# Other slots for VectorE's side work, and GpSimd's copy of rows in eight pieces, in the second layer of a fused two-layer kernel

## The diff under test

The choice of experts, the sigmoids, the moments and norm of the rows, two parts of the picking, both reciprocals, the first keys and the three chunks of second values get other slots. The copy of rows is issued as eight copies of 256 columns where it was one of 2048 with a broadcast source. The scatters wait for other counts of exponentials.

```diff
 ORDER_C = [
-    (1, "post", "va1", "dve"), (1, "own", "v11", "act"), (2, "post", "wo", "dve"), (2, "own", "v10", "act"),
-    (2, "pre", "k0", "dve"), (4, "own", "v12", "act"), (4, "pre", "k2", "dve"), (5, "post", "lnT", "act"),
+    (1, "post", "va1", "dve"), (2, "own", "v11", "act"), (2, "post", "wo", "dve"), (2, "own", "v12", "act"),
+    (3, "pre", "k0", "dve"), (4, "own", "v10", "act"), (4, "pre", "k2", "dve"), (5, "post", "lnT", "act"),
     (5, "pre", "k4", "dve"), (6, "pre", "k1", "act"), (6, "pre", "k3", "dve"), (7, "own", "r0", "act"),
     (8, "post", "router", "dve"), (9, "pre", "k5", "act"), (9, "pre", "xT", "dve"), (10, "own", "va0", "dve"),
     (11, "post", "shared_up", "act"), (11, "pre", "k7", "dve"), (11, "pre", "q0", "act"), (12, "pre", "v00", "dve"),
@@
-                parts_y = [(3, moments_y), (4, norm_y), (10, choose), (10, sigmoids), (11, weigh),
-                           (12, shared_silu), (13, lambda p: pick(p, range(2, 6))), (15, lambda p: pick(p, range(0, 2))), (15, lambda p: pick(p, range(6, 8))), (15, place_end)]
+                parts_y = [(2, moments_y), (3, norm_y), (9, choose), (11, sigmoids), (11, weigh),
+                           (12, shared_silu), (13, lambda p: pick(p, range(0, 2))), (14, lambda p: pick(p, range(2, 6))), (14, lambda p: pick(p, range(6, 8))), (15, place_end)]
@@
                 def inverses(i, par, n):
-                    for v, at in enumerate((4, 13)):
+                    for v, at in enumerate((6, 11)):
                         if n == at:
                             inverse(i, par, v)
@@
                     pool.wait_ge(y_normed, p + 1)
                     wait(pool, scattered, 16 * TOP_K * p)
-                    nc.gpsimd.tensor_copy(rows[:, :, 0:D], x1ln[:].unsqueeze(1).to_broadcast([NQ, TOP_K, D])).then_inc(kept_rows, 1)
+                    for k in range(TOP_K):
+                        mv = nc.gpsimd.tensor_copy(rows[:, k, 0:D], x1ln[:])
+                    mv.then_inc(kept_rows, 1)
@@
                 def spaced(p, k):
 
-                    pool.wait_ge(exped, H * (p + 2) + 5 + 3 * k // 4)
+                    pool.wait_ge(exped, H * (p + 2) + 4 + 4 * k // 4)
```

## The program it belongs to

```python
# x: (32, 112, 256), ctx_512: (32, 375, 128); 16 heads of 64
qh, kh, vh = heads(layernorm(x) @ Wq), heads(ctx @ Wk), heads(ctx @ Wv)
x = x + tanh(g_xattn[1]) * (softmax(qh @ kh.T / 8) @ vh @ Wo + bo)
# mixture of experts: 64 experts, 8 for each of the 3584 rows, and a shared one
xf = layernorm(x)
shared = silu(xf @ Ws_up) @ Ws_down
aff = xf @ centroids.T
_, idx = top_k(aff + expert_biases, 8)
w = sigmoid(take(aff, idx)); w = w / (sum(w) + 1e-8)
routed = sum over the 8 chosen e of w_e * silu(xf @ W_up[e]) @ W_down[e]
x = x + tanh(g_ffn[1]) * (shared + routed)
```

## Baseline

| | |
|---|---|
| median of 3 runs | 2479.35 us (2479.06 to 2480.36) |
| the profiled execution's own time | 2483.43 us |
| its span in the profile | 2481.7 us |
| busy over the span: PE, DVE, ACT, POOL | 95%, 64%, 62%, 29% |
| granted TensorE clock from 1000 to 1900 us | 1.00 |
| DVE busy from 1000 to 1900 us | 624.72 us |
| ACT busy from 1000 to 1900 us | 532.62 us |
| GpSimd's copy of rows, L1889 | 31 times, 1892 ns each, first at 874.9 us, last at 2008.5 us |

### One profiled run, no edit

How to read it: one execution, slowest core, us unless ns; L and a number is a source line. 1 busy time by engine, 2 the same in 40 slices (tenths; PEclk the granted TensorE clock), 3 DMA queues, 4 the chain that set the end, 5 groups by cost and what they waited for, 6 DMA issues and landing times. The chain is left out here.

```text
span 2481.7 us, 62583 instructions
## 1 busy us (share of the span) xinstructions
PE 2349.7 (95%) x19886; PEld 1800.8 (73%) x19887; DVE 1600.3 (64%) x4876; ACT 1550.4 (62%) x4718; POOL 728.9 (29%) x870
## 2 busy tenths in 40 slices
PE   7999999999998999999999999999999969999996
PEld 5788788778776566766666666666666648888885
DVE  4777777777774466766766767767767753343338
ACT  2777777777774456556555565555655636777770
POOL 2000000000000023232232232232332346777771
PEclk8999999999999899999999999999999979999999
DMA  5111111111111401111111111111111166777779
GB/s 160 40 43 47 45 42 47 46 41 47 48 35 40 133 28 42 37 43 41 38 43 39 40 43 39 40 43 37 42 43 36 33 181 188 216 218 212 210 264 379
DMA packets 145294, 210.11 MB, mean 85 GB/s; under 512 B 23976, under 2 KB 108506, under 8 KB 145026
## 3 DMA queue, kind: packets, MB, share of 16 engines
q1 hardware_dynamic: 114322, 139.92, 19.0%
q0 software_dynamic: 26544, 60.21, 7.3%
q10 hardware_dynamic: 4160, 6.55, 0.7%
HBM read 118.21 MB, written 96.75 MB: 87 GB/s over the span
## 5 line engine op out<-in xcount | busy, mean ns | idle before, releaser
L1459 ACT ACTIVATE wup<-bank,nmax 112x375 f32<-112x375 f32 x512 | 294.7, 586 | 89.7 <-DVE nmax L1571 88.5
L766 ACT ACTIVATE prob<-bank,nmax 112x375 f32<-112x375 f32 x512 | 291.8, 579 | 66.5 <-DVE nmax L844 62.5
L844 DVE TENSOR_REDUCE nmax<-bank 112x1 f32<-112x375 f32 x512 | 255.0, 540 | 68.6 <-PE bank L588 68.6
L1571 DVE TENSOR_REDUCE nmax<-bank 112x1 f32<-112x375 f32 x512 | 255.3, 541 | 17.2 <-PE bank L1254 17.2
L1910 POOL DMA_INDIRECT expert_rows<-rows,ids x248 | 237.2, 957 | 78.7 <-issue 50.1
L1326 PE MATMUL bank<-wv,wup 128*128 128x512 f32 (+1 forms) x384 | 202.1, 622 | 23.5 <-DVE wup L1643 22.8
L1487 ACT COPY wup<-bank 128x512 f32<-128x512 f32 (+1 forms) x160 | 95.2, 595 | 205.1 <-PE bank L1326 205.1
L1877 POOL TENSOR_TENSOR stats<-stats,neg_half 112x1 f32<-112x1 f32 x64 | 35.7, 557 | 621.8 <-DVE stats L1602 621.8
L1020 POOL TENSOR_TENSOR stats<-stats,neg_half 112x1 f32<-112x1 f32 x64 | 35.1, 548 | 618.9 <-DVE stats L874 614.9
L1465 ACT COPY pT<-bank 128x336 f32<-128x336 f32 x512 | 202.2, 454 | 15.8 <-PE bank L1261 13.8
L1261 PEld LDWEIGHTS bank<-ident,wup 112*128 112x128 f32 x1536 | 166.0, 142 | 62.2 <-issue 40.2
(11 more groups left out here) (284 smaller groups left out, 5233.7 us busy)
## 6 DMA issues: line engine op xcount, KB each, us to landing
xr<-expert_rows SPq DMA_DIRECT2D x274, 129.0 KB
wup<-expert_results SPq DMA_DIRECT2D x14, 1024.0 KB, 18.0
wdn<-expert_results SPq DMA_DIRECT2D x14, 1024.0 KB, 20.5
wdn<-in_L_ffn_W_down_dram SPq DMA_DIRECT2D x8, 1024.0 KB, 12.0
expert_rows<-nowhere SPq DMA_DIRECT2D x56, 129.0 KB, 2.9
x_and_h_in<-stage SPq DMA_DIRECT2D x32, 224.0 KB, 2.4
xt<-x_and_h_in SPq DMA_DIRECT2D x32, 224.0 KB, 2.8
context_turned<-ctxT SPq DMA_DIRECT2D x32, 187.5 KB, 2.3
```

The lines of the kernel that those rows point to most:

```text
L766: nc.scalar.activation(prob[:, n % RING, :NK], s_bank[r][:NQ, :NK], ACT.Exp, bias=nmax[:, r:r + 1], accum_out=rsum[:, par, h:h + 1]).then_ ...
L844: nc.vector.tensor_reduce(nmax[:, r:r + 1], s_bank[r][:NQ, :NK], AX, ALU.max, negate=True).then_inc(maxed, 1)
L1459: nc.scalar.activation(prob[:, n % RING, :NK], s_bank[r][:NQ, :NK], ACT.Exp, bias=nmax[:, r:r + 1], accum_out=rsum[:, par, n:n + 1]).then_ ...
L1571: nc.vector.tensor_reduce(nmax[:, r:r + 1], s_bank[r][:NQ, :NK], AX, ALU.max, negate=True).then_inc(maxed, 1)
```

## Forecast, written ahead of the run

TensorE was taken to set the second layer's pace, busy 879.73 of 900 us. At most 25 us gained, less 3 us for small new waits: 2479.35 - 22 = 2457 us, range 2450 to 2474.

## On the chip

The edit saved 1.3% of the run time.

| | before | after |
|---|---|---|
| median | 2479.86 us (2479.06 to 2484.04, 4 runs) | 2449.64 us (2446.78 to 2451.94, 4 runs) |
| ratio | | 0.9874, 95% interval 0.9857 to 0.9891 |
| span in the profile | 2481.7 us | 2447.4 us |
| PE busy, 1000 to 1900 us | 879.73 us | 899.04 us |
| first and last start of the second layer's scores (L1254) | 824.3 and 2000.4 us | 822.3 and 1967.5 us |

The change made the kernel 1.3% faster, 30.2 us by the medians. The two profiled executions lie 34.3 us apart (that of the kernel before was one of its slower ones, 2483.43 us). Most of it lies in the second layer's loop: from the first to the last scores it took 2000.4 - 824.3 = 1176.1 us and takes 1967.5 - 822.3 = 1145.2 us, 30.9 us less.

What follows compares the result with a forecast made beforehand.

Steps and rivals of the forecast that it cites:

- The cause: Second layer's loop: the first value chunk waits 0.80 us for VectorE's k7 copy; a VectorE-GpSimd clash loses 1.2 us.
- two halves: Router's chain: choice earlier, sigmoids and weights behind the k7 copy; GpSimd's copy: eight pieces let VectorE in. No separate sizes.
- the sum: Second layer's wait before the first value chunk: at most 0.80 us x 31 sequences = 25 us gained.
- The second term: Second layer's slots: 3 us taken off for small new waits (v11 and v12 in one slot, later maxima after v00).
- The other moves: Remaining slot changes in the second layer: work shifts between neighbouring slots where PE has no wait; no size given.
- The way in which it could have ended slower: Back-to-back pieces shut VectorE out at the reciprocals' spread; later values wait for ScalarE: net 0.3 us/sequence lost, 2489 us; slower 0.07.
- the quarter of a microsecond: GpSimd's copy in eight pieces: VectorE gets in after about a quarter of a microsecond, against most of 1.89 us before.

## Review

### Why the prediction was right in its cause and short in its size

The forecast was 2457 us with a range from 2450 to 2474 us; measured were 2449.64 us, 0.4 us below the range.

The cause was right. TensorE sets the pace of the second layer, and all that it had left to lose was one stop in each sequence: the first value chunk waited for VectorE to copy key pair 7 out of its bank. VectorE came late because the router's chain stood ahead of that copy and one operation of the chain was held by GpSimd's long copy of rows (in 19 of 24 sequences the two-input one that ends the choice, in four a later one). In the changed kernel that operation takes 0.22 us in place of 1.46 us, the stop is gone, and TensorE is busy for 899.04 of 900 us, where it had been busy for 879.73. That is the main cause of the gain: the second layer from first to last scores is 30.9 us shorter, and the time from the last projection to the end is 460.7 us as before. The kernel before has one sequence in 24 in which GpSimd's copy came after the chain; there the operation took 0.22 us and TensorE did not stop.

The clash was measured by taking one thing at a time. With GpSimd's copy in eight pieces and nothing else changed the kernel took 2453.41 us; with only the chain moved, 2449.33 us; with both, 2448.02 us; all beside 2481.21 us for the kernel before. The forecast spoke of two halves, as if both were at work. In fact either is enough, since each by itself brings the key copy to its end before the queries ahead of the values are done, or (with the pieces alone) at most 0.18 us too late, and beyond that next to nothing is left to win: a sequence took 36.50 us with the pieces alone, 36.44 us with the chain alone and 36.43 us with the whole change.

The step that failed is the sum: "at most 0.80 us x 31 sequences = 25 us". The 0.80 us were the idle time that the profile records at a stop, 19.2 us over 24 stops. It was called a ceiling, and it was not one. When TensorE doesn't stop, the values start 0.16 us before the recorded end of the queries ahead of them; when it stops, that overlap is lost as well and isn't recorded, and from the values' start to the next group it took 0.06 us more. So a stop cost its record and 0.22 us, 1.02 us where the sum had 0.80. The count was a little too high: the profile of the kernel before has 28 stops, not 31, with 22.8 us on record, and with 0.22 us for each they come to 29 us, where the loop became 30.9 us shorter. By starts, with the sequence that had no stop in the mean, a sequence took 37.40 us and takes 36.43 us: 0.97 us, and 31 x 0.97 = 30 us, which is what was measured. Three unread operations on VectorE in the changed kernel made the stop again, with a recorded wait of 0.31 us, and the sequence got 0.57 us longer, to 37.00 us; in the kernel before and three more versions, with 0.23 to 1.34 us on record for a sequence, it got longer by 0.21 to 0.28 us more than the record. The Trainium skill, page "TensorE: Matmul & The Clock Gate", section "Step-by-step: what each phase is for", says that the end of one matmul overlaps the beginning of the next in a stream, and that a lone one cannot hide it. The traces agree in kind: the next group starts 0.16 us before the recorded end of the one before.

The second term, 3 us taken off for new small waits, was also wrong: there were none; the profile has no wait of a matmul between 1000 and 1900 us. Without it and with 0.80 us the forecast would have been 2455 us, and the price of a stop alone is what was missing: with 0.97 us and without the 3 us it would have been 2449 us.

"The other moves shift work between neighbouring slots where PE has no wait" was said too easily, and came out right only because the other parts had made room. The second reciprocals in slot 11, alone, made the kernel slower, 2499.7 us beside 2481.02, for they stand ahead of the key copy. With all new slots but those of the chain, and the copy of rows in one piece, it took 2467.53 us beside 2481.21: there the reciprocals' loss and a gain nobody had forecast meet. The gain is that the first keys' copy no longer stands between the projection and the moments, so that GpSimd's copy of rows starts 1.5 us sooner and is over when the chain's operation begins. First keys and norm moved, and nothing else, gave 2455.04 us beside 2482.16; the norm moved without the keys gave nothing, 2480.35 us beside 2481.02.

The way in which it could have ended slower did not happen: the pieces do not shut VectorE out. With the pieces alone the same operation of the chain took 0.29 us on average, though it ran amid them, and the most that any operation of the chain was held, in the sequence that was looked at, was 0.21 us (0.43 in place of 0.22). A piece takes 0.42 us on average, not the quarter of a microsecond that the forecast gave it, and eight of them 2.99 us in place of 1.89 us.

Not tried were the first keys moved without the norm, the new slots of the second values and of the picks, and the new scatter counts, each by itself. With chain and pieces in place, all of the other slots together changed the time by less than can be measured.

### What to carry to other kernels

When one engine is busy nearly all the time, look for the few places where it stops, and price each by the distance between starts with and without the stop, not by the idle column alone: here a stop with 0.80 us on record cost 1.02 us. Look then not only at the operation that is waited for, but at what its engine does ahead of it in program order, and at any of those operations that takes many times what its like takes elsewhere (1.46 against 0.23 us). Where several cures would each free the same wait, their gains don't add up; the simplest, here two entries of a table or one copy cut up, brings all or nearly all, and what is moved into the room that it made should be checked against how much there is (1.55 us fitted here, 2.27 us did not).

### What the runs showed of the hardware

GpSimd's copy, SBUF to SBUF, holds some of VectorE's operations and not others. In the kernel before, MAX8 (0.22 us), MATCH_REPLACE8 (0.21 us, its eight values loaded by an instruction of their own) and the oT product with one input in PSUM (0.62 to 0.63 us) ran during or across the copy at their usual speed; the TENSOR_TENSOR with both inputs in SBUF waited for its end (1.46 us in place of 0.23, ending 0.08 us behind the copy), and so, where the copy met them, did the SCALAR_TENSOR_TENSOR, also with two inputs in SBUF (up to 1.89 us in place of 0.22), and the TENSOR_SCALAR (up to 1.79 us in place of 0.20; up to 1.47 us when the chain is moved). In two versions with the copy in one piece it also held the spread of the reciprocals, a COPY with a broadcast input: up to 1.31 us in one and once 1.95 us in the other, in place of 0.43. The Trainium skill, page "SBUF — State Buffer", section "Who interferes with whom", has this as a rule: the port pair that the two engines share is an exclusive lock, a VectorE operation with two SBUF inputs contends for it with a GpSimd operation that reads SBUF, and for one in a mode that uses both port pairs the first to issue has it for the whole instruction. The traces agree: both kinds of two-input operation waited for the end of the copy. That the TENSOR_SCALAR and the COPY were in such a mode is not in the traces; they were held the same way. The runs with pieces show the use of "for the whole instruction": cut up, the copy held VectorE's operations by about 0.3 us at most (the spread of the reciprocals up to 0.70 us in place of 0.43).

The cut has a price on GpSimd: eight copies of 112x256 take 2.99 us, one of 112x2048 takes 1.89 us.
